# Cross-attention and a ternary-sign FFN on one core: whole-array value projection, weights made on ScalarE, low parts on GpSimd, and a new order of the turns

**Trace summary.** One profiled execution on the slowest core, in us unless ns is written; L12 is line 12 of the kernel. 1 busy time (PEld: TensorE's weight loads), 2 busy tenths in 40 slices (PEclk: granted clock), 3 DMA queues, 4 the chain that ended last, 5 costly groups with the idle time before them and its releaser, 6 DMA issues.

```text
span 242.9 us, 7860 instructions
## 1 busy us (share of the span) xinstructions
PE 227.8 (94%) x3230; PEld 184.0 (76%) x3230; DVE 202.5 (83%) x459; ACT 126.1 (52%) x261; POOL 118.0 (49%) x123
## 2 busy tenths in 40 slices
PE   7579699699999999999999999999999999999993
PEld 7448577578787878888787878888787878777671
DVE  3787999999999979997899879997899789882411
ACT  2426336246557564657365564766375536465540
POOL 2358473644464834492646635491762415416060
PEclk9979999889999999999999999999999999999998
DMA  5796000000000000100001000100001000101011
GB/s 151 190 300 183 4 3 4 3 0 3 3 5 3 0 3 3 31 18 1 4 0 46 3 3 0 46 3 0 7 1 46 0 5 0 46 1 43 3 43 43
DMA packets 12451, 7.58 MB, mean 31 GB/s; under 512 B 1792, under 2 KB 11392, under 8 KB 12416
## 3 DMA queue, kind: packets, MB, share of 16 engines
q1 hardware_dynamic: 11264, 6.75, 9.9%
q10 hardware_dynamic: 1152, 0.33, 0.6%
HBM read 4.98 MB, written 2.10 MB: 29 GB/s over the span
## 4 chain that ended last, share of the span: by engine, by line
PE 88%; DVE 4%; DMA 2%; issue 2%; ACTq 1%; POOL 1%; ACT 1%
PE ffn_ps L375 25%; PE score_ps L276 15%; PE score_ps L317 7%; PE ffn_ps L364 6%; PE score_ps L388 6%; PE misc_ps L336 6%; PE misc_ps L341 5%; PE misc_ps L304 4%; PE misc_ps L276 4%; PE misc_ps L349 3%; PE misc_ps L295 3%; PE misc_ps L296 3%; DMA bv_c<-in_L_xattn_b_v_dram 2%; DVE row_max L676 1%; DVE shifted L681 1%
## 5 line engine op out<-in xcount | busy, mean ns | idle before, releaser
L375 PE MATMUL ffn_ps<-h,w 128*128 128x512 f32 x256 | 66.6, 403 | 0.0
L591 POOL TENSOR_TENSOR rs<-ve,minus_half 128x2 f32<-128x2 f32 x32 | 23.9, 748 | 85.1 <-DVE ve L660 85.1
L375 PEld LDWEIGHTS ffn_ps<-h,w 128*128 128x128 f32 x256 | 46.1, 188 | 10.9 <-DVE h L686 1.1
L676 DVE TENSOR_REDUCE row_max<-score_ps 128x8 f32<-128x512 f32 x64 | 41.6, 682 | 5.6 <-PE score_ps L317 5.6
L489 ACT ACTIVATE probs<-score_ps 128x512 f32<-128x512 f32 x64 | 36.4, 606 | 15.5 <-PE score_ps L276 15.5
L610 POOL TENSOR_TENSOR h<-h_full,h 128x512 fp32r<-128x512 f32 x24 | 30.8, 1291 | 24.7 <-ACT h L484 24.7
L681 DVE TENSOR_TENSOR shifted<-score_ps,row_max 128x512 f32<-128x512 f32 x64 | 41.5, 681 | 0.0
L276 PE MATMUL score_ps<-ident,shifted 128*128 128x128 f32 x256 | 34.9, 281 | 3.7 <-DVE shifted L681 3.7
L598 POOL TENSOR_TENSOR k_bd<-k_nat,own_head 128x1024 f32<-128x1024 f32 x16 | 30.5, 1903 | 7.5 <-ACT k_nat L515 7.5
L276 PEld LDWEIGHTS score_ps<-ident,shifted 128*128 128x128 f32 x256 | 29.6, 145 | 5.7 <-DVE shifted L681 4.2
L686 DVE SCALAR_TENSOR_TENSOR h<-ffn_ps,h 128x512 fp32r<-128x512 f32 x32 | 21.3, 686 | 8.6 <-ACT h L475 8.6
(11 more groups left out here) (77 smaller groups left out, 322.8 us busy)
## 6 DMA issues: line engine op xcount, KB each, us to landing
out_dram<-x_all SPq DMA_DIRECT2D x8, 256.0 KB, 2.3
x_all<-in_x_dram SPq DMA_DIRECT2D x1, 512.0 KB, 7.8
ctx_all<-in_ctx_dram SPq DMA_DIRECT2D x1, 512.0 KB, 6.2
x_all<-in_x_dram SPq DMA_DIRECT2D x2, 128.0 KB, 3.4
ctx_all<-in_ctx_dram SPq DMA_DIRECT2D x2, 128.0 KB, 3.3
k_sb<-in_L_ffn_k_dram SPq DMA_DIRECT2D x1, 256.0 KB, 4.9
x_all<-in_x_dram SPq DMA_DIRECT2D x1, 256.0 KB, 6.2
ctx_all<-in_ctx_dram SPq DMA_DIRECT2D x1, 256.0 KB, 6.6
```

Source lines behind the costliest of these rows:

```text
L375: mm = pe.matmul(ps_of(f"l1_{m}")[:], w1[:, k, m * P:(m + 1) * P], h1[:, part, k, :], start=(k == 0 and part == 0), stop=(k == FM - 1 and ...
L676: dve.tensor_reduce(row_max[u][:], by_row(score_ps[u]), AX.X, ALU.max).then_inc(max_made[u], 1)
```

**Old kernel.**

| | before |
|---|---|
| median of 3 runs | 244.75 us (244.39 to 244.91) |
| the profiled execution: its own time, and its span in the trace | 244.74 us, 242.9 us |
| busy TensorE (PE) | 227.8 us, 94% of the span |
| busy VectorE (DVE) | 202.5 us, 83% |
| busy ScalarE (ACT) | 126.1 us, 52% |
| busy GpSimd (POOL) | 118.0 us, 49% |
| chain that ended last, by engine | PE 88%, DVE 4%, DMA 2%, issue 2% |
| mean granted TensorE clock | 0.983 of full speed |

**Task.**

```python
# x, ctx: (64, 64, 128) f32; 16 heads of 8; scores are per batch of 64 queries and 64 keys
def xattn(q, k, v):                       # k = v = ctx
    query, key, value = proj(q, w_q, b_q), proj(k, w_k, b_k), proj(v, w_v, b_v)   # y = x @ w.T + b, split in heads
    attn = softmax(einsum('bhqd,bhkd->bhqk', query, key) / sqrt(8))
    y = einsum('bhqk,bhkd->bhqd', attn, value)           # heads put together again
    return einsum('bsd,ed->bse', y, w_o) + b_o

def ffn(x):                               # k0: 256x512, k1: 512x512, k2: 512x128 booleans
    dense = lambda k, h: h @ where(k, 1.0, -1.0)
    h = relu(s0 * dense(k0, concatenate([x, -x], axis=-1))) * 2
    h = relu(s1 * dense(k1, h)) * 2
    return s2 * dense(k2, h)

x = x + xattn(layernorm(x), ctx, ctx)
x = x + ffn(layernorm(x))
```

**Change tried.** It makes the values of a chunk by two matmuls with 128 tokens (two batches) on the output partitions, where eight with 64 tokens stood before, and ScalarE then copies them out by four copies instead of two, across the partition halves. ScalarE makes the weights of layers 1 and 2, which VectorE made; the low part of the fourth block of layer 1 moves from VectorE to GpSimd, with a full-precision copy made by ScalarE as for the other three. The load of the value bias gets a semaphore of its own. The order of the calls in all four engines' loops and the assignment of the PSUM banks are new. The loop of TensorE is shown in full; of GpSimd's the new order alone, and those of ScalarE and VectorE are left out.

```diff
-LAG = 5
-BY_POOL = 3
+LAG = 6
+BY_POOL = 4
 BANKS = {
-    "misc0": [("pv_a", 2), ("wo_a", 2), ("qk_b", 1), ("front_t_a", 0), ("v_b", 1), ("qk_a", 0)],
-    "misc1": [("xn2_t_a", 3), ("xn2_t_b", 3), ("v_a", 1), ("pv_b", 2), ("wo_b", 2)],
-    "score0": [("scores_a", 1), ("scores_b", 1)],
+    "misc0": [("pv_b", 2), ("wo_b", 2), ("pv_a", 1)],
+    "misc1": [("xn2_t_b", 3), ("v_a", 1), ("front_t_a", 0), ("qk_a", 0), ("v_b", 1), ("front_t_b", 0), ("qk_b", 0), ("y", 4)],
+    "score0": [("scores_a", 1), ("y_t", 4), ("scores_b", 1)],
     "score1": [("scores_a", 1), ("scores_b", 1)],
-    "score2": [("y", 5), ("scores_a", 1), ("scores_b", 1)],
-    "score3": [("front_t_b", 1), ("scores_a", 1), ("y_t", 4), ("scores_b", 1)],
+    "score2": [("scores_a", 1), ("scores_b", 1)],
+    "score3": [("xn2_t_a", 3), ("scores_a", 1), ("wo_a", 2), ("scores_b", 1)],
     "ffn0": [("l1_2", 4), ("l0_0", 3), ("l0_2", 3), ("l1_0", 3)],
-    "ffn1": [("l1_1", 4), ("l1_3", 4), ("l0_1", 3), ("l0_3", 3)],
+    "ffn1": [("l0_1", 3), ("l0_3", 3), ("l1_1", 3), ("l1_3", 3)],
 }
...
-        in_w, in_b, in_bo, in_k0, in_k, in_s = (sem(n) for n in ("in_w", "in_b", "in_bo", "in_k0", "in_k", "in_s"))
+        in_w, in_b, in_bv, in_bo, in_k0, in_k, in_s = (sem(n) for n in ("in_w", "in_b", "in_bv", "in_bo", "in_k0", "in_k", "in_s"))
...
             def project_v(c):
                 o = misc("v", c)
-                w = wv_t[:].rearrange("m (a b d) -> m b a d", b=2, d=DH)
-                for n in range(NB):
-                    keys = front[c % 2][:, 1, n * SEQ:(n + 1) * SEQ]
-                    for r in range(2):
-                        mm = pe.matmul(o[r * SEQ:(r + 1) * SEQ, n * SEQ:(n + 1) * SEQ].rearrange("p (a d) -> p a d", d=DH),
-                                       keys, w[:, r], start=True, stop=True)
+                for t in range(TILES):
+                    mm = pe.matmul(o[:, t * P:(t + 1) * P], front[c % 2][:, 1, t * P:(t + 1) * P], wv_t[:], start=True, stop=True)
                 mm.then_inc(v_made, 1)
...
             turn(ffn_ps[0], 0, w_nat, 4).then_inc(w_turned, 1)
             for i in range(turns):
-                if live(i - 2):
-                    values(first(i - 2))
-                if i == 1:
-                    pe.wait_ge(bv_made, 1)
-                    pe.matmul(ffn_ps[1][:, 0:P], bv_rep[:], wo_t[:], start=True, stop=True).then_inc(bo_made, 1)
                 if live(i - 3):
                     turn_xn2(first(i - 3))
-                if live(i - 4):
-                    layer1(i - 4, 0, 1)
-                    layer1(i - 4, 1, 0)
-                    layer1(i - 4, 1, 1)
+                if live(i - 2):
+                    turn_scores(second(i - 2), 0)
+                if live(i - 4):
+                    layer1(i - 4, 3, 1)
                     layer1(i - 4, 2, 0)
+                if live(i - 3):
+                    turn_xn2(second(i - 3))
+                if live(i - 1):
+                    scores(first(i - 1))
+                if live(i - 4):
                     layer1(i - 4, 2, 1)
-                if live(i - 2):
-                    turn_scores(second(i - 2), 2)
-                    turn_scores(second(i - 2), 3)
-                    turn_scores(second(i - 2), 0)
-                if live(i - 3):
-                    turn_xn2(second(i - 3))
-                if live(i - 5):
-                    turn_y(i - 5)
-                if live(i - 2):
-                    turn_scores(second(i - 2), 1)
-                if live(i - 1):
-                    turn_front(second(i - 1))
-                if live(i - 4):
-                    layer1(i - 4, 3, 0)
-                if live(i - 2):
-                    project_out(first(i - 2))
-                if live(i - 1):
-                    scores(first(i - 1))
+                if live(i - 3):
+                    layer0(i - 3, 1)
+                if live(i - 1):
                     project_v(first(i - 1))
-                if live(i - 4):
-                    layer1(i - 4, 3, 1)
-                if live(i - 3):
-                    layer0(i - 3, 0)
-                if live(i - 1):
-                    project_qk(second(i - 1))
                 if live(i - 2):
                     values(second(i - 2))
                 if live(i):
                     turn_front(first(i))
                 if live(i - 1):
+                    turn_scores(first(i - 1), 0)
                     turn_scores(first(i - 1), 3)
-                    turn_scores(first(i - 1), 1)
-                    project_v(second(i - 1))
-                    turn_scores(first(i - 1), 2)
-                    turn_scores(first(i - 1), 0)
+                if live(i - 3):
+                    layer0(i - 3, 0)
                 if live(i - 4):
                     layer2(i - 4, 0)
                 if live(i - 3):
-                    layer0(i - 3, 1)
-                    layer0(i - 3, 2)
-                if live(i - 4):
-                    layer2(i - 4, 1)
+                    layer0(i - 3, 3)
                 if live(i):
                     project_qk(first(i))
                 if live(i - 2):
+                    project_out(first(i - 2))
+                if live(i - 1):
+                    turn_scores(first(i - 1), 1)
+                    turn_scores(first(i - 1), 2)
+                if live(i - 3):
+                    layer0(i - 3, 2)
+                if live(i - 4):
+                    layer2(i - 4, 1)
+                if live(i - 3):
+                    layer1(i - 3, 1, 0)
+                if live(i - 1):
+                    project_v(second(i - 1))
+                    scores(second(i - 1))
+                if live(i - 3):
+                    layer1(i - 3, 1, 1)
+                    layer1(i - 3, 0, 0)
+                    layer1(i - 3, 0, 1)
+                if live(i - 2):
                     project_out(second(i - 2))
-                if live(i - 3):
-                    layer0(i - 3, 3)
-                    layer1(i - 3, 0, 0)
-                if live(i - 1):
-                    scores(second(i - 1))
+                if i == 1:
+                    pe.wait_ge(bv_made, 1)
+                    pe.matmul(ffn_ps[1][:, 0:P], bv_rep[:], wo_t[:], start=True, stop=True).then_inc(bo_made, 1)
+                if live(i):
+                    turn_front(second(i))
+                if live(i - 3):
+                    layer1(i - 3, 3, 0)
+                if live(i):
+                    project_qk(second(i))
+                if live(i - 1):
+                    values(first(i - 1))
+                    turn_scores(second(i - 1), 3)
+                    turn_scores(second(i - 1), 1)
+                if live(i - 4):
+                    turn_y(i - 4)
+                if live(i - 1):
+                    turn_scores(second(i - 1), 2)
...
-                src = ps_of("v", c)[:, 0:NB * SEQ].rearrange("p (a j d) -> p a j d", j=2, d=DH)
-                dst = v_bd[c % 2][:].rearrange("p b g (j x) -> p (b g) j x", x=2 * DH)
+                src = ps_of("v", c)[:, 0:TILES * P].rearrange("p (t g j r d) -> p t g j r d", g=G, j=2, r=2, d=DH)
+                dst = v_bd[c % 2][:].rearrange("p (t b) g (j x) -> p t b g j x", b=2, x=2 * DH)
                 for r in range(2):
-                    rows = slice(r * SEQ, (r + 1) * SEQ)
-                    cp = act.copy(dst[rows, :, 0:3:2, r * DH:(r + 1) * DH], src[rows])
+                    for b in range(2):
+                        cp = act.copy(dst[r * SEQ:(r + 1) * SEQ, :, b, :, 0:3:2, r * DH:(r + 1) * DH], src[b * SEQ:(b + 1) * SEQ, :, :, :, r])
                 cp.then_inc(kept["v"], 1)
...
-                    act.wait_ge(in_b, 48)
+                    act.wait_ge(in_b, 32)
...
+            def make_w1():
+                act.wait_ge(in_k, 32)
+                act.wait_ge(w0_made, 1)
+                act.activation(w1[:], k1_sb[:], ACT.Identity, scale=s_sgn2[:, 1:2], bias=s_nsgn[:, 1:2]).then_inc(w1_made, 1)
+            def make_w2():
+                act.wait_ge(in_k, 32)
+                act.wait_ge(minus_one_made, 1)
+                act.activation(w2[:], k2_sb[:], ACT.Identity, scale=2.0, bias=minus_one[:, 0:1]).then_inc(w2_made, 1)
             for n, w in enumerate((w_q, w_k, w_v, w_o)):
                 act.dma_start(w_nat[:, n, :], w).then_inc(in_w, 16)
-            for col, b in ((bq_c, b_q), (bk_c, b_k), (bv_c, b_v)):
+            for col, b in ((bq_c, b_q), (bk_c, b_k)):
                 act.dma_start(col[:], b.rearrange("(p e) -> p e", e=1)).then_inc(in_b, 16)
+            act.dma_start(bv_c[:], b_v.rearrange("(p e) -> p e", e=1)).then_inc(in_bv, 16)
             act.dma_start(bo_row[:], b_o.partition_broadcast(P)).then_inc(in_bo, 16)
...
+                if live(i - 4):
+                    bias_x(second(i - 4))
+                if live(i - 6):
+                    lo_h2(i - 6, 3)
+                if live(i - 3):
+                    spread_k(second(i - 3))
+                if live(i - 6):
+                    lo_h2(i - 6, 2)
+                if live(i - 2) and i > 2:
```

(246 more changed lines are left out.)

**After the run.** The kernel now needs 3.4% more time.

The changed kernel takes 252.68 us (252.20 to 252.92, 4 runs) against 244.83 us: 1.0335 times before, with a 95% interval of 1.0298 to 1.0373. It is 7.9 us slower.

The account below looks back on a forecast made before the run. The prediction took TensorE to bound the kernel. From 244.75 us it took 1.5 us each for value projection, fill and better overlap, added 1 us for the drain, and forecast 241.3 us, between 237.0 and 246.0.

Parts of the forecast that it names:

- TensorE bounds the steady stretch: Steady stretch: TensorE busy 30.00 of 30 us at full clock; only the fill leaves it time, 2.96 us between 30 and 60 us.
- The value projection saves 0.07 to 0.2 us a chunk: Value projection: two whole-array matmuls replace eight half-array ones, saving 1 to 3 us over 16 chunks, counted as 1.5 us.
- Weights on ScalarE and the early first queries give 1.5 us in the fill: Fill: VectorE loses 1.34 us of weight making, first queries no longer wait 1.7 us for the value bias; 1.5 us counted.
- The fourth low part on GpSimd costs about 1 us in the drain: Drain: GpSimd needs 1.291 us behind another ScalarE pass, VectorE took 0.685 us; about 1 us comes back.
- The new order overlaps fill and drain better, 1.5 us: Fill and drain: both fronts in one turn and first values a turn earlier may overlap them better, 1.5 us gained.
- The strongest way to slower: PSUM bank with eight users in turn: TensorE waits 0.6 us more a pair, fill gains nothing, 248 us; slower had chance 0.22.

**Why the prediction was wrong.**

The main cause of the slowdown is the new order of the calls, with the PSUM banks that go with it. With everything else of the change but the old order and banks, the kernel takes 244.94 us (1.0027 times before); with the new order, 252.68 us (1.0335). And the new order loses most of this through one instruction that the diff does not touch: VectorE's scaling of the second layer norm, which now meets work of GpSimd and is held up by it. With this scaling moved to GpSimd, the new order takes 246.73 us (1.0103), so three quarters of the distance of 3.1% are gone. The same move makes the old order slower, to 246.24 us (1.0067); measured against that, nine tenths are gone. The interval of 1.0103 is 0.8% either way, so neither share is exact.

Where the time goes, as TensorE's idle time by stretch (length less busy time, from the windows of each kernel):

| | to 90 us | 90 to 210 us | 210 us to the end of the span | TensorE busy | span |
|---|---|---|---|---|---|
| old order, all other changes | 12.6 | 0.0 | 5.6 | 224.6 | 242.8 |
| the changed kernel | 15.1 | 1.2 | 8.5 | 225.9 | 250.7 |
| the changed kernel, scaling on GpSimd | 12.6 | 0.3 | 7.5 | 224.4 | 244.7 |

The fill gives back all of its 2.5 us with the scaling on GpSimd, the middle and the drain 0.9 and 1.0 us, and 1.5 us of busy time go as well; 1.9 us in the drain stay with the new order. Even then the idle time of the fill is that of the old order, and no less.

Point by point:

- *TensorE bounds the steady stretch.* Right. It is busy for 90.00 of 90 us between 90 and 180 us. That it leaves time in the fill alone was not right: of its 15.1 idle us before, 4.2 lay behind 210 us. Feed-forward results of successive pairs of chunks were added to x 26.83 us apart before and are 26.72 us apart after.
- *The value projection saves 0.07 to 0.2 us a chunk.* Right, at the upper end: in the old order with all other changes a pair of chunks takes 26.43 us instead of 26.83, 0.2 us a chunk. It does not show in the projection's own busy time there, 0.70 us a chunk where it was 0.69; in the new order that is 0.61.
- *Weights on ScalarE and the early first queries give 1.5 us in the fill.* Too large. The value projection, these weights and the bias's semaphore alone, in the old order, gain 1.9 us (0.9921), most of which the 0.4 us for each pair explains. There the first pair's result is added at 100.84 us, where it was added at 100.88 us before: of the 1.5 us, next to nothing had arrived by then.
- *The fourth low part on GpSimd costs about 1 us in the drain.* Right: alone it costs 1.3 us (1.0052).
- *The new order overlaps fill and drain better, 1.5 us.* This is the step that failed, in sign and in size: the order costs 7.5 us. It counted on two fronts in one turn and on earlier values, and put at nothing that an instruction can take longer in another place. The scaling does: 19 of its 36 instructions take over 0.7 us in the changed kernel, where 6 took 1.31 us before, and the mean went from 503 to 814 ns. In the steady stretch TensorE stays full beside this; in fill and drain TensorE waits for it.
- *The strongest way to slower was a chain of PSUM bank hand-overs, 0.6 us a pair, 248 us.* The side was right and the mechanism is not what the runs show: the time for each pair did not grow over before, and most of the loss lies at the two ends. A smaller loss by pair is there: 26.72 us against 26.43 us in the old order with all other changes, 0.29 us a pair, with TensorE counted busy throughout in both. Moving the scaling to GpSimd leaves it (26.71 us). Whether bank hand-overs cause it was not tested.

The sign of it could be read in the kernel before: six of its 36 scalings took 1.31 us where the median was 342 ns, each of them beside a low part that GpSimd had just begun. GpSimd lists the spreading of the keys (1.90 us) right behind the reciprocal roots of the second norm in the old loop too; but VectorE came to the scaling only microseconds after the root, when the spreading was over (the first two lines are GpSimd's, the third is VectorE's, kernel before):

```profile
146.44 0.71 POOL L591 TENSOR_TENSOR rs<-ve,minus_half 128x2 f32<-128x2 f32 x1 [1.52 <-DVE ve L660]
147.12 1.90 POOL L598 TENSOR_TENSOR k_bd<-k_nat,own_head 128x1024 f32<-128x1024 f32 x1
...
150.78 1.56 DVE L220 TENSOR_SCALAR xn<-x_all,mv,rs 128x128 f32<-128x128 f32 x2
```

What is new is VectorE's order. For the first chunk of a pair only two short calls, 0.42 and 0.68 us, now stand between the statistics that GpSimd's root waits for and the scaling that needs the root. So VectorE comes to the scaling just as the root ends and GpSimd's next call begins. For the second chunk the next calls of the steady stretch, another root and GpSimd's own scaling, do no harm; in the drain these have run out, and low parts come next. In the fill of the changed kernel the partner is the spreading of the keys:

```profile
40.82 0.71 POOL L614 TENSOR_TENSOR rs<-ve,minus_half 128x2 f32<-128x2 f32 x1 [1.02 <-PE score_ps L316]
41.49 1.89 POOL L621 TENSOR_TENSOR k_bd<-k_nat,own_head 128x1024 f32<-128x1024 f32 x1
...
41.58 2.57 DVE L222 TENSOR_SCALAR xn<-x_all,mv,rs 128x128 f32<-128x128 f32 x2
...
45.83 0.65 PE L335 MATMUL misc_ps<-probs,v_bd 128*32 128x64 f32 x32 [1.63 <-DVE x_all L731]
```

VectorE spends 2.57 us on what takes 0.61 us alone; the addition of the attention (x_all) stands behind it in VectorE's queue, and TensorE waits 1.63 us for that. With GpSimd's low parts cut to 64 of 512 columns, which leaves the spreading as it is, the new order took 248.07 us and the old one 244.38 us: a third to a half of the loss belongs to the low parts (their zeroing at the start cost the old order about 1 us more than the new) and the rest to what the cut leaves.

What stays open: the order and its PSUM banks were not run apart, and the last 1.9 us of the drain were not isolated. The trace of the kernel with the scaling on GpSimd shows TensorE waiting there 1.6 us for the last low part and 1.2 us for the scaling, where the old order with all other changes shows 0.9 us and none. Nor was a scaling on VectorE tried that does not collide: on ScalarE it ended the collision, but stood behind other calls there, and the kernel took 261.38 us.

**What to carry to other kernels.**

When calls are put in a new order, look not only at what each waits for but at what will run beside it: where VectorE comes to an SBUF-to-SBUF scaling just as GpSimd's root releases it, as here, it meets GpSimd's next call (a place for the scaling a few calls later was not tried). Price a new order separately in the fill, the steady stretch and the drain, since a slower instruction that a full engine hides in the middle can be paid for at both ends, as here. And give each part of a change its own run in the old order; here two local parts came out as predicted, and only so was the order left as the cause.

**What the runs showed of the hardware.**

A VectorE scaling by row, 128x128 f32 from SBUF to SBUF, took 334 to 349 ns alone and up to 1899 ns beside GpSimd, while GpSimd's low parts kept their time (1289 ns, 1291 ns before). It is a wait, not a shared rate: each of the 19 long ones of the changed kernel started while a GpSimd instruction ran (a spreading of the keys, an addition of the bias or a low part) and ended 0.08 us after that one's end, however long it still ran. Two scalings that met three low parts in a row took 2.43 us together. Not every GpSimd instruction does this: a scaling that began and ended within GpSimd's 128x2 root, or within its own scaling of a tile, took 336 to 344 ns in the changed kernel.

The Trainium skill, "SBUF — State Buffer", section "Who interferes with whom", states that VectorE and GpSimd share one pair of SBUF ports, which a VectorE instruction in a two-port mode and a GpSimd instruction hold for their whole length, so that the other one blocks. The trace agrees with it in the 2.43 us beside 0.61 us for the same two instructions; that GpSimd's root and its own scaling did not hold VectorE up (336 to 344 ns) is not in that rule, and for these the measurement stands.
